# Second pair of attended values: one f32 copy by ScalarE, rounded and split by GpSimd; value and output weights, masks and waits in another order

### Which function is being tuned?

```python
xn = layernorm(x)
Q, K, V = (einsum('hmd,bsm->bshd', W, xn) + b)         # 16 heads of 64
S = where(causal, -inf, einsum('bqhd,bkhd->bhqk', Q, K)) / sqrt(64)
attn = einsum('bhqk,bkhd->bqhd', softmax(S), V)
A = einsum('em,bqe->bqm', W_O, attn.reshape(b, s, 1024)) + b_O
gate = sigmoid((xn @ Wq.T) @ routers.T)                # 255 inner nodes
leaf_prob = product of branch probabilities over the 8 levels   # 256 leaves
F = (leaf_prob @ leaf_values) @ Wout_w.T + Wout_b
out = x + A + F
```

### What does the change do?

ScalarE copies the second pair's attended values once, unrounded, to an SBUF buffer `at_f`. GpSimd rounds them from there and makes the rest, at the end of its slot. TensorE waits for the copy alone before it writes ps_x again. Beside this, the masks are cut by head, normalizing uses another VectorE operation, some waits are dropped, the value weights are split ahead of the slots, the output and leaf weights in later slots, and several calls change places in the slots.

```diff
 @block.sync
-            load(bv_b[:], ..., loaded_v)
+            load(bv_b[:], ..., loaded_bv)
 @block.tensor
 def attend
-                    wait(pe, at_split, 2 * q)
+                    wait(pe, at_split[0], q)
+                    wait(pe, at_kept, q)
 def project_out
-                wait(pe, at_split, 2 * (q + 1))
+                for j in range(2):
+                    wait(pe, at_split[j], q + 1)
 def gate_logits
-                wait(pe, v_kept, QUADS * b + 2)
-                wait(pe, at_split, 2 * (QUADS * b + 1 - V_LAG) + 1)
+                wait(pe, at_kept, QUADS * b + 1 - V_LAG + 1)
 def slot
+                if n == 0 and is_row(b - 2):
+                    transpose_out(b - 2)
                 if is_quad(q + 1):
                     project(2 * q + 2)
+                if n == 0 and is_row(b - 1):
+                    transpose_leaves(b - 1)
                 if is_quad(q - T_LAG):
                     transpose_probabilities(2 * (q - T_LAG))
-                if n == 0 and is_row(b - 1):
-                    transpose_leaves(b - 1)
-                if n == 0 and is_row(b - 2):
-                    transpose_out(b - 2)
                 if q == 0:
+                    values(0, 0)
                     make_lw()
-                    values(0, 0)
 @block.vector
 def mask_scores(p, h)
-                wait(dve, pt_done[1], p - PBUF + 1)
-                wait(dve, exp_done, p - LBUF + 1)
-                wait(dve, s_done, 4 * (p + 1))
+                if h == 0:
+                    wait(dve, s_done, 4 * (p + 1))
 def normalize
-                    last = V.tensor_scalar(xn[:, t, :], xin[b % 2][:, t, :], mv[:, t, 0:1], rstd[:, t:t + 1],
-                                           ALU.subtract, ALU.mult)
+                    last = V.scalar_tensor_tensor(xn[:, t, :], xin[b % 2][:, t, :], mv[:, t, 0:1],
+                                                  rstd[:, t:t + 1].to_broadcast([P, DM]), ALU.subtract, ALU.mult)
 def slot
-                    mask_scores(2 * q)
-                    mask_scores(2 * q + 1)
-                if is_quad(q - V_LAG):
-                    split_attended(q - V_LAG, 1)
+                    mask_scores(2 * q, 0)
                 if is_quad(q - 1):
                     invert_totals(2 * q - 1)
+                if is_quad(q):
+                    mask_scores(2 * q, 1)
+                    mask_scores(2 * q + 1, 0)
+                if is_quad(q):
+                    mask_scores(2 * q + 1, 1)
                 if is_quad(q - V_LAG):
                     round_attended(q - V_LAG)
...
-                if q == 0:
-                    split_weights(wv_hi[:], wv_lo[:], wv_f[:], wv_rounded, wv_split)
...
                 if q == 0:
+                    add_out_biases()
+                if q == 2:
                     split_out_weights()
-                if q == 1:
+                if q == 3:
                     split_leaf_weights()
+            split_weights(wv_hi[:], wv_lo[:], wv_f[:], wv_rounded, wv_split)
+            dve.wait_ge(loaded_bv, 16)
             dve.wait_ge(mask_made, 1)
             run(slot)
 @block.scalar
-            def round_attended(q):
+            def keep_attended(q):
                 wait(act, pv_done, 4 * (q + 1))
-                wait(act, wo_done, q - 1)
-                A.activation(at_hi[q % 2][:, 1, :], ps_at[1][:, 0:SEQ], ACT.Copy).then_inc(at_rounded[1], 1)
+                wait(act, at_split[1], q - 1)
+                A.activation(at_f[q % 2][:], ps_at[1][:, 0:SEQ], ACT.Copy).then_inc(at_kept, 1)
 def slot
+                if is_quad(q):
+                    exponentials(2 * q + 1, 1)
                 if n == 3 and is_row(b - 1):
                     keep_sum(b - 1)
                 if n != 2 and is_quad(q + 1):
                     keep_projected(2 * q + 3)
-                if is_quad(q):
-                    exponentials(2 * q + 1, 1)
-                if q == FIRST:
-                    round_value_weights()
                 if q == 0:
                     keep_lw()
+                if q == 1:
                     round_out_weights()
...
+            round_value_weights()
 @block.gpsimd
+            def split_attended(q):
+                wait(pool, at_kept, q + 1)
+                wait(pool, wo_done, q - 1)
+                G.tensor_copy(at_hi[q % 2][:, 1, :], at_f[q % 2][:]).then_inc(at_rounded[1], 1)
+                wait(pool, at_rounded[1], q + 1)
+                G.tensor_tensor(at_lo[q % 2][:, 1, :], at_f[q % 2][:], at_hi[q % 2][:, 1, :].bitcast(f32),
+                                ALU.subtract).then_inc(at_split[1], 1)
 def slot
+                if is_quad(q - V_LAG):
+                    split_attended(q - V_LAG)
```

More of the change, by code:

```diff
@@ L118, in attention_and_tree_ffn @@
         at_lo = [sb(f"at_lo{i}", [P, 2, SEQ], f32r) for i in range(2)]
+        at_f = [sb(f"at_f{i}", [P, SEQ]) for i in range(2)]
         ps_s = [[bank(f"ps_s{j}{h}") for h in range(2)] for j in range(2)]
@@ L132, in attention_and_tree_ffn @@
         loaded_v = sem("loaded_v")
+        loaded_bv = sem("loaded_bv")
         loaded_leaves = sem("loaded_leaves")
@@ L154, in attention_and_tree_ffn @@
         out_bias_made = sem("out_bias_made")
+        waits_over = sem("waits_over")
         x_in = [sem("x_in0"), sem("x_in1")]
@@ L193, in attention_and_tree_ffn @@
         at_rounded = [sem("at_rounded0"), sem("at_rounded1")]
-        at_split = sem("at_split")
+        at_kept = sem("at_kept")
+        at_split = [sem("at_split0"), sem("at_split1")]
         wo_done = sem("wo_done")
@@ L240, in _ @@
             load(wv_f[:].rearrange("m (h d) -> m h d", h=HEADS), wv.rearrange("h m d -> m h d"), loaded_v)
-            load(bv_b[:], bv.rearrange("h d -> (h d)")[None, :].to_broadcast([P, E]), loaded_v)
+            load(bv_b[:], bv.rearrange("h d -> (h d)")[None, :].to_broadcast([P, E]), loaded_bv)
             load_x(1)
@@ L406, in gate_logits @@
                     pe.wait_ge(rw_split, 1)
-                wait(pe, v_kept, QUADS * b + 2)
-                wait(pe, at_split, 2 * (QUADS * b + 1 - V_LAG) + 1)
+                    pe.wait_ge(v_kept, 2)
+                wait(pe, at_kept, QUADS * b + 1 - V_LAG + 1)
                 for t in range(QT):
@@ L417, in transpose_leaves @@
                 wait(pe, leaf_made, b + 1)
-                wait(pe, v_kept, min(QUADS * (b + 1) + 1, SLOTS))
-                wait(pe, at_split, 2 * (QUADS * (b + 1) - V_LAG) + 1)
+                wait(pe, at_kept, QUADS * (b + 1) - V_LAG + 1)
                 for c in range(LC):
@@ L447, in values @@
                 if n == 0:
-                    wait(pe, xt_split, b + 1)
-                    wait(pe, at_split, 2 * (QUADS * b - 1 - V_LAG) + 1)
+                    if b == 0:
+                        pe.wait_ge(xt_split, 1)
+                    wait(pe, at_kept, QUADS * b - 1 - V_LAG + 1)
                 elif n == 1:
@@ L456, in values @@
                 else:
-                    wait(pe, v_kept, QUADS * b + n)
-                    wait(pe, at_split, 2 * (QUADS * b + n - 1 - V_LAG) + 1)
+                    if b == 0:
+                        pe.wait_ge(v_kept, n)
+                    wait(pe, at_kept, QUADS * b + n - 1 - V_LAG + 1)
                 if b == 0 and n == 0:
@@ L544, in split_out_weights, with add_out_biases @@
                 split_weights(wo_hi[:], wo_lo[:], wo_f[:], wo_rounded, wo_split)
+            def add_out_biases():
                 dve.wait_ge(loaded_out, 3 * 16)
@@ L556, in invert_totals, with mask_scores @@
                 V.reciprocal(inv[p % LBUF][:], total[p % LBUF][:]).then_inc(inv_made, 1)
-            def mask_scores(p):
-                wait(dve, pt_done[1], p - PBUF + 1)
-                wait(dve, exp_done, p - LBUF + 1)
-                wait(dve, s_done, 4 * (p + 1))
[L562 to L567, removed]
+            def mask_scores(p, h):
+                if h == 0:
+                    wait(dve, s_done, 4 * (p + 1))
+                for t, (lo, hi) in enumerate(((0, P), (P, BLOCKS))):
+                    last = V.tensor_tensor_reduce(p_sb[p % PBUF][:, h, lo:hi], ps_s[p % 2][h][:, lo:hi],
+                                                  mask[:, lo:hi], 1.0, MASKED, ALU.add, ALU.min,
+                                                  low[p % LBUF][:, h, t:t + 1])
+                last.then_inc(low_made[h], 1)
             def row_stats(b):
@@ L575, in row_stats @@
                 wait(dve, half_stats, b + 1)
+                dve.sem_inc(waits_over, 1)
                 for t in range(QT):
@@ L609, in round_attended @@
                 V.tensor_copy(at_hi[q % 2][:, 0, :], ps_at[0][:, 0:SEQ]).then_inc(at_rounded[0], 1)
-            def split_attended(q, j):
-                wait(dve, at_rounded[j], q + 1)
+            def split_attended(q):
+                wait(dve, at_rounded[0], q + 1)
                 wait(dve, wo_done, q - 1)
-                V.tensor_tensor(at_lo[q % 2][:, j, :], ps_at[j][:, 0:SEQ], at_hi[q % 2][:, j, :].bitcast(f32),
```

(32 more changed lines are left out.)

### What does the profiler show before the change?

How to read it: one execution, slowest core, us unless ns; L and a number is a source line. 1 busy time by engine, 2 the same in 40 slices (tenths; PEclk the granted TensorE clock), 3 DMA queues, 4 the chain that set the end, 5 groups by cost and what they waited for, 6 DMA issues and landing times.

```text
span 997.2 us, 39960 instructions
## 1 busy us (share of the span) xinstructions
PE 972.5 (98%) x14486; PEld 909.8 (91%) x14486; DVE 777.3 (78%) x3405; ACT 842.5 (84%) x3049; POOL 623.8 (63%) x909
## 2 busy tenths in 40 slices
PE   5799999999999999999999999999999999999997
PEld 4699999999999999999999999999999999999996
DVE  3688877877777877877877877877877877877874
ACT  4698888888888888888888888888888888888883
POOL 1576666666566666566666566666566666566663
PEclk9899999999999999999999999999999999999999
DMA  4000000000000000000000000000000000000000
GB/s 137 7 8 13 8 13 8 14 12 13 8 12 9 13 12 13 8 13 8 13 13 13 8 13 8 13 13 13 8 13 9 12 13 13 8 12 10 8 8 12
DMA packets 23602, 14.10 MB, mean 14 GB/s; under 512 B 4592, under 2 KB 22768, under 8 KB 23408
## 3 DMA queue, kind: packets, MB, share of 16 engines
q1 hardware_dynamic: 23408, 11.55, 4.8%
HBM read 7.35 MB, written 4.19 MB: 12 GB/s over the span
## 4 chain that ended last, share of the span: by engine, by line
PE 95%; DVE 2%; ACT 1%; issue 1%; DMA 1%; SPq 0%; DVEq 0%; ACTq 0%
PE ps_s L322 16%; PE ps_s L309 15%; PE ps_w L393 10%; PE ps_t L264 9%; PE ps_x L371 7%; PE ps_o L371 7%; PE ps_t L265 6%; PE ps_t L266 6%; PE ps_x L264 5%; PE ps_x L266 4%; PE ps_x L265 4%; PE ps_w L433 2%; PE ps_x L423 2%; DVE p_sb L564 1%; PE ps_w L401 1%
## 5 line engine op out<-in xcount | busy, mean ns | idle before, releaser
L836 POOL TENSOR_TENSOR p_sb<-p_sb,inv 128x256 f32<-128x256 f32 (+1 forms) x512 | 413.7, 830 | 337.5 <-DVE inv L556 337.5
L726 ACT ACTIVATE p_sb<-p_sb,low 128x128 f32<-128x128 f32 (+1 forms) x1024 | 455.5, 450 | 34.1 <-DVE low L564 31.4
L564 DVE CUSTOM_DVE_ANT_0 p_sb<-ps_s,mask 128x128 f32<-128x128 f32 (+1 forms) x1024 | 294.9, 352 | 119.6 <-PE ps_s L309 119.1
L322 PE MATMUL ps_s<-ident,p_sb 128*128 128x128 f32 x1536 | 209.3, 272 | 0.5 <-DVE low L564 0.5
L726 ACT ACTIVATION_READ_ACCUMULATOR p_sb<-p_sb,low 128x1 f32 x1024 | 199.0, 194 | 0.0
L309 PE MATMUL ps_s<-qk 64*64 64x128 f32 (+3 forms) x4096 | 194.8, 306 | 0.0
L371 PE MATMUL ps_x<-pt_sb,v_sb 64*64 64x64 f32 (+2 forms) x2560 | 187.2, 270 | 1.5 <-DVE pt_sb L551 1.1
L371 PE MATMUL ps_o<-pt_sb,v_sb 64*64 64x64 f32 (+2 forms) x2560 | 187.2, 270 | 0.5 <-PE ps_o L371 0.5
L322 PEld LDWEIGHTS ps_s<-ident,p_sb 128*128 128x128 f32 x1536 | 173.8, 140 | 1.2 <-issue 0.7
L737 ACT ACTIVATE qk<-ps_t,nbq 128x256 f32<-128x256 f32 x256 | 119.6, 467 | 55.4 <-PE ps_t L266 55.4
L371 PEld LDWEIGHTS ps_o<-pt_sb,v_sb 64*64 64x64 f32 x2560 | 159.2, 133 | 7.3 <-PE ps_o L371 1.0
(11 more groups left out here) (89 smaller groups left out, 1766.5 us busy)
## 6 DMA issues: line engine op xcount, KB each, us to landing
xin<-in_x SPq DMA_DIRECT2D x64, 64.0 KB, 2.3
out<-res SPq DMA_DIRECT2D x64, 64.0 KB, 2.1
wqt<-in_wq_t SPq DMA_DIRECT2D x2, 256.0 KB, 3.4
wkt<-in_wk_t SPq DMA_DIRECT2D x2, 256.0 KB, 4.4
wv_f<-in_wv SPq DMA_DIRECT2D x1, 512.0 KB, 6.1
bv_b<-in_bv SPq DMA_DIRECT2D x1, 512.0 KB, 7.3
wo_f<-in_wo SPq DMA_DIRECT2D x1, 512.0 KB, 4.1
lvt<-in_leaf_values_t SPq DMA_DIRECT2D x1, 128.0 KB, 2.8
```

Source lines behind the costliest of these rows:

```text
L322: last = nc.tensor.transpose(ps_s[p % 2][h][:, n * P:(n + 1) * P], p_sb[p % PBUF][:, h, n * P:(n + 1) * P], ident[:])
L564: last = V.tensor_tensor_reduce(p_sb[p % PBUF][:, h, lo:hi], ps_s[p % 2][h][:, lo:hi], mask[:, lo:hi], 1.0, MASKED, ALU.add, ALU.min, low[ ...
L726: last = A.activation(p_sb[p % PBUF][:, h, lo:hi], p_sb[p % PBUF][:, h, lo:hi], ACT.Exp, bias=low[p % LBUF][:, h, t:t + 1], scale=-1.0, ac ...
L836: last = G.tensor_tensor(s[:, :, lo:hi], s[:, :, lo:hi], r[:, :, t:t + 1].to_broadcast([P, 2, hi - lo]), ALU.mult)
```

### What were the times without the change?

| | |
|---|---|
| time, median of 3 | 995.97 us |
| profiled execution, its own time | 999.12 us |
| span of that execution | 997.2 us |
| TensorE matmuls busy | 972.5 us (98%) |
| VectorE | 777.3 us (78%) |
| ScalarE | 842.5 us (84%) |
| GpSimd | 623.8 us (63%) |
| chain that ended last | PE 95%, DVE 2%, ACT 1%, issue 1%, DMA 1% |

### Did it help?

Change in run time: -2.6%.

The changed kernel takes 969.64 us (969.23 to 971.4, 4 runs) against 995.85 us beside it. The ratio is 0.9741, with a 95% interval of 0.9724 to 0.9758: 26.2 us less, where 4.0 us had been forecast.

What follows compares the result with a forecast made beforehand. The prediction took TensorE to bound the kernel, with no change in the steady part. Its terms for start and tail summed as 996.0 - 1.5 - 3.0 + 0.5 = 992.0 us, range 988.5 to 998.0.

Steps and rivals of the forecast that it cites:

- the start: Before the steady part: value-weight wait gone, 1.5 us, and first tanh sooner through output weights split later, 3.0 us less.
- the tail: Last output projection waits for the split, two GpSimd passes in place of one VectorE pass: about 0.5 us more.
- the steady part: Between 320 and 800 us: no change expected, as TensorE's matmuls are busy 479.2 of 480 us.
- TensorE's freer use of the second bank: TensorE's use of the second pair's bank: earlier release worth little, since TensorE hardly waits there.
- The copy and split in every slot: Work moved in each slot, VectorE giving up 128 subtractions of 0.42 us: takes nothing off the end directly.
- the estimated 187: GpSimd's two passes for each of 128 subtractions, at 0.73 us a pass: 187 us more, 811 of 997 us in all.
- The strongest way to the other side: Moved exponentials or GpSimd's queue delay TensorE 0.1 us in 128 slots: 12.8 us more, 1005 us; chance of slower 0.17.

### Why was the prediction wrong?

The change was forecast to take 4.0 us off, all at the start and the tail, and took 26.2 us off. The direction came out right, but the forecast had it from the start alone, which is 5.2 of the 26.2 us. (ps_x is the PSUM bank that holds the second pair's attended values and then, in turn, the values, logits or leaves.)

**The step that failed, and the main cause of the outcome: the steady part was put at nothing, because TensorE's matmuls are busy 479.2 of 480 us in it.** TensorE stood still for about 0.6 us in each of 32 rows, until VectorE had finished subtracting from the bank ps_x. Before the change, its next product into that bank started 0.14 to 0.15 us after the subtraction ended, in all four slots of a row. The trace showed these gaps as busy, for a group of six transposes is drawn 0.82 us long although the next step can start 0.57 us after the group's start. With ScalarE's one copy releasing the bank and GpSimd making both halves from it, and nothing else changed, the row went from 29.95 to 29.35 us and the kernel took 976.45 us, 19.2 us less. When the four writers of the bank were made to wait for a later VectorE operation on another bank, everything else of the new path kept, the row was 30.97 us and the time 1027.21 us; with the same wait for an event long past it was 977.63 us.

**TensorE's freer use of the second bank was called worth little, since it hardly waits there: wrong, from the same reading.** In the view of waits of the kernel before, only these lines name this bank's subtraction with TensorE's next product into the bank:

```profile
PE ps_x L423 <- DVE at_lo L614: 0.4, 1, 0.4
...
PE ps_x L264 <- DVE at_lo L614: 0.2, 1, 0.2
```

That is 0.6 us in 997 us. But the view lists only gaps between drawn ends and starts. The matmul count gave it away: 7240 in 480 us before, 7424 after, of the same instructions. It could have been seen in the kernel before: the same six transposes are followed after 0.57 us by a step that needs another bank, and after 0.69 to 0.84 us by one that needs ps_x, 0.15 us behind the subtraction. (In the slot with 0.69 us that writer, the transposes of the leaves, takes 0.65 us even with the bank free, so that the wait there was 0.04 us.)

**The copy and split in every slot were to take nothing off the end by moving work from engine to engine: this held.** With the copy and early release kept but the subtraction given back to VectorE, the kernel took 966.47 us, with VectorE busy for 782.3 us. What counted was who held the bank, not who had the work. GpSimd's two passes took 0.40 and 0.73 us, where 0.73 us had been taken for each, so that its busy time rose by 136 us and not by the estimated 187; it had the room.

**The start was put at 1.5 + 3.0 us: the size was near, the account of it incomplete.** With the start alone changed the kernel took 990.48 us, 5.2 us less. The waits for the value weights and the first tanh shrank from 1.6 and 4.5 us to none and 1.7, which is 4.4 us. But the clock, which had stood at 1.2 GHz (0.50) between 24 and 28 us, also stayed at 2.4 GHz, and this had not been in the sum. How much of the 5.2 us it gave was not separated, so the near hit does not show that the account was right.

**The tail was put at 0.5 us more: mis-sized.** The last output projection started 2.20 us after the start of the last attend matmul, where it had been 2.09 us before: 0.1 us more. It waited 0.3 us for GpSimd's split, where it had waited 0.23 us for VectorE's.

**The strongest way to the other side was 0.1 us of new waiting in each slot, and 1005 us: it did not come.** The view of waits has 1.5 us in all for kept queries and keys before the scores, in four places. As that view can hide short waits, the row says more: it was 29.34 us in the changed kernel and 29.35 us with the exponentials left behind the kept queries and keys.

The sum of the parts: the new way of the second pair and the new start together, with masks, other orders and normalizing untouched, gave 970.41 us against 969.64 us for the whole change. What the rest of the change does is within the measurement.

The subtraction on VectorE is 3.2 us faster than on GpSimd (966.47 against 969.64 us; the intervals of the two ratios just touch), and the row is 29.26 against 29.34 us. Of these 0.08 us, 0.05 lie in one place: in the third slot the projection behind the transposes starts 0.57 us after their start with VectorE's subtraction, and on average 0.62 us after it with GpSimd's. Why was not followed.

### What carries over to other kernels?

Where an engine looks full, count its instructions in a stretch and compare starts with starts: here the same group of matmuls was followed at once by one step and 0.12 to 0.27 us later by another, and this was a wait that the busy time covered. In this kernel it paid to empty a PSUM bank that TensorE needs again by one plain copy as soon as it is written, and to make everything else from the copy. Work between engines that all have room moved almost for free (3.2 us between the two places of 128 subtractions, near the noise); a bank held through two of them in turn cost 19 us.

### What did the runs show of the hardware that was not expected?

- Waits of 0.04 to 0.27 us on TensorE between two groups of matmuls left hardly any idle time in the trace: 480 of 480 us busy and 479.2 of 480 us busy stood for 7424 and 7240 matmuls.
- From the end of a VectorE operation on ps_x to the start of TensorE's product that waited for it, 0.14 to 0.15 us passed, in all four slots, in the kernel before and with the start alone moved. It was 0.15 us from the rounding of ps_o too, where TensorE was made to wait for that.
- One more wait instruction that is already met, on TensorE, in four places of a row, changed nothing: a row of 29.35 us with it and without it.
- Normalizing's VectorE pass of 128x128 ran from 0.34 to 1.08 us, with a median of 0.48; with the other operation of the changed kernel it was 0.34 to 1.13 us, median 0.79. In the slot above, a pass of 1.08 us ran beside a GpSimd pass of 1.04 us and delayed the masks.
